# Linear attention with a gate: which semaphores TensorE waits for ahead of its values and state products

## The diff under test

At the values product (L750) TensorE waited for the hand-back of each of the four banks of masked scores; now it waits for the last of the four. In the first tile of a block it waited, ahead of the state product, for five banks that values pass through; now for the last hand-back of values alone. The wait on `o_lo` ahead of the numerator, which repeats one that stood ahead of the output projection of the tile before, is gone. The step before is passed along so that the counts can be worked out. Products, their order and all other engines are as they were.

```diff
-    def __init__(self, i, off, parts, base):
-        self.i, self.off, self.parts, self.base = i, off, parts, base
+    def __init__(self, i, off, parts, base, prev=None):
+        self.i, self.off, self.parts, self.base, self.prev = i, off, parts, base, prev
...
         def from_state(st, c):
 
-            pe.wait_ge(o_lo.handle, o_lo.at(st.lin(TPB, st.off, c)))
             if first_tile(st, c):
                 return
...
         def from_tile(st, c):
 
-            for u in scores_of(c):
-                if c:
-                    pe.wait_ge(free[st.bank(u)].handle, st.freed(u))
-                else:
-                    pe.wait_ge(free[BANK[u]].handle, st.before(BANK[u]) + CREDIT)
+            masked_last = scores_of(c)[-1]
+            if c:
+                pe.wait_ge(free[st.bank(masked_last)].handle, st.freed(masked_last))
+            else:
+                pe.wait_ge(free[BANK[masked_last]].handle, st.prev.freed(masked_last))
...
                     if c == 0:
-                        for k in banks_of("V"):
-                            pe.wait_ge(free[k].handle, free[k].at(st.before(k)))
+                        values_last = ("V", (TPB - 1, 1))
+                        pe.wait_ge(free[BANK[values_last]].handle, st.prev.freed(values_last))
```

More of the change, by code:

```diff
@@ L464, in run @@
         after_first()
-        body(Step(0, -1, ("proj", "turn"), base_m1))
+        st = Step(0, -1, ("proj", "turn"), base_m1)
+        body(st)
         for t in range(n_blocks - 2):
-            body(Step(0, t, ALL, base_at(t)))
+            st = Step(0, t, ALL, base_at(t), st)
+            body(st)
         t = n_blocks - 2
-        body(Step(0, t, ("attn", "proj"), base_at(t)))
-        body(Step(0, t + 1, ("attn",), [a + b for a, b in zip(base_at(t), per_bank(("attn", "proj")))]))
+        st = Step(0, t, ("attn", "proj"), base_at(t), st)
+        body(st)
+        body(Step(0, t + 1, ("attn",), [a + b for a, b in zip(base_at(t), per_bank(("attn", "proj")))], st))
     def kv_before(st, c, each=1):
```

## The computation

```python
qp = phi(proj(Wq, bq))            # phi(y) = elu(y) + 1
kp = phi(proj(Wk, bk))
v = proj(Wv, bv)
def step(carry, inp):             # over the tokens of a sequence
    kv, ksum = carry
    kt, vt, qt = inp
    kv = kv + jnp.einsum('bhd,bhe->bhde', kt, vt)
    ksum = ksum + kt
    num = jnp.einsum('bhd,bhde->bhe', qt, kv)
    den = jnp.einsum('bhd,bhd->bh', qt, ksum)[..., None] + EPS
    return ((kv, ksum), num / den)
...
x = x + (out @ Wo.T + bo)
```

## Baseline

| what | value |
|---|---|
| time, median of 3 runs | 1939.05 us (1938.36 to 1940.44) |
| the profiled execution's own time | 1939.27 us |
| its span | 1937.6 us |
| TensorE products busy (PE) | 1904.0 us, 98% of the span |
| TensorE weight loads busy (PEld) | 1671.4 us, 86% |
| VectorE busy (DVE) | 1586.2 us, 82% |
| ScalarE busy (ACT) | 664.3 us, 34% |
| GpSimd busy (POOL) | 891.4 us, 46% |
| granted TensorE clock, mean | 0.997 |

### Its profile

The page is one execution under the profiler, slowest core; times in us unless marked ns, Lnnn a source line. Parts: engine busy times, 40 slices in busy tenths (PEclk is TensorE's granted clock), DMA queues, the critical chain, the costliest instruction groups (busy, mean ns, idle before and its releaser), DMA issues. The chain is left out here.

```text
span 1937.6 us, 60626 instructions
## 1 busy us (share of the span) xinstructions
PE 1904.0 (98%) x25412; PEld 1671.4 (86%) x25412; DVE 1586.2 (82%) x3379; ACT 664.3 (34%) x1297; POOL 891.4 (46%) x979
## 2 busy tenths in 40 slices
PE   7999999999999999999999999999999999999997
PEld 6788888888888888888888888888888888888886
DVE  6878878887879888778878987887788897878787
ACT  4333333333333233333333333333332333323331
POOL 4355443455443554534554445545345544355422
PEclk9999999999999999999999999999999999999998
DMA  6343234433343432333423334323433334333222
GB/s 202 94 133 106 92 111 125 127 110 104 100 127 110 128 118 74 127 121 115 122 99 105 116 111 138 113 85 111 132 116 116 98 96 129 113 126 119 75 72 84
DMA packets 171202, 218.03 MB, mean 113 GB/s; under 512 B 24369, under 2 KB 85809, under 8 KB 170929
## 3 DMA queue, kind: packets, MB, share of 16 engines
q1 hardware_dynamic: 168528, 213.59, 34.7%
q10 hardware_dynamic: 2400, 0.55, 0.1%
HBM read 151.02 MB, written 63.04 MB: 110 GB/s over the span
## 5 line engine op out<-in xcount | busy, mean ns | idle before, releaser
L1258 POOL TENSOR_TENSOR k_sum<-k_sum,q_raw 128x512 f32<-128x512 f32 x128 | 165.0, 1290 | 556.2 <-DVE q_raw L933 556.2
L836 ACT ACTIVATE e_tmp<-ring,bias_n 128x512 f32<-128x512 f32 x256 | 176.1, 688 | 509.9 <-PE ring L651 506.8
L922 DVE TENSOR_TENSOR s_mask<-ring,causal 128x512 f32<-128x512 f32 x512 | 314.9, 678 | 0.0
L669 PE MATMUL ring<-wv_hi,xt_hi 128*128 128x260 f32 x1024 | 299.3, 292 | 0.0
L669 PE MATMUL ring<-wo_hi,o_hi 128*128 128x260 f32 x1024 | 287.8, 282 | 1.2 <-ACT o_hi L886 1.0
L669 PE MATMUL ring<-wv_lo,xt_hi 128*128 128x260 f32 x1024 | 288.8, 282 | 0.0
L669 PE MATMUL ring<-wv_hi,xt_lo 128*128 128x260 f32 x1024 | 288.8, 282 | 0.0
L669 PE MATMUL ring<-wo_lo,o_hi 128*128 128x260 f32 x1024 | 288.4, 282 | 0.0
L669 PE MATMUL ring<-wo_hi,o_lo 128*128 128x260 f32 x1024 | 287.3, 284 | 0.9 <-DVE o_lo L1170 0.9
L886 ACT ACTIVATE o_hi<-num_ps 128x512 fp32r<-128x512 f32 x128 | 76.4, 597 | 475.0 <-PE num_ps L750 474.9
L651 PE MATMUL ring<-xt_hi,wk_hi 128*128 128x512 f32 x512 | 207.9, 406 | 5.2 <-DVE xt_lo L998 3.2
(11 more groups left out here) (140 smaller groups left out, 4060.3 us busy)
## 6 DMA issues: line engine op xcount, KB each, us to landing
x_tok<-in_x SPq DMA_DIRECT2D x128, 256.0 KB, 3.7
res<-in_x SPq DMA_DIRECT2D x128, 256.0 KB, 2.8
out<-res SPq DMA_DIRECT2D x128, 256.0 KB, 2.1
x_in<-in_x_t SPq DMA_DIRECT2D x124, 256.0 KB, 4.6
keys_turned<-k_turned SPq DMA_DIRECT2D x112, 256.0 KB, 2.0
k_tok<-keys_turned SPq DMA_DIRECT2D x448, 64.0 KB, 2.0
x_rows<-moments_rows SPq DMA_DIRECT2D x31, 512.0 KB, 3.7
k_t<-in_wk_t SPq DMA_DIRECT2D x4, 256.0 KB, 8.3
```

What stands on the lines that cost most here:

```text
L669: mm = pe.matmul(bank[:, 0:HW], rows[a](k), w[b][:, k, h, :], start=n == 0, stop=n == 3 * KD - 1)
L836: act.activation(e_tmp[:, m], bank, ACT.Relu, bias=bias_n[:, m, g:g + 1], scale=-1.0).then_inc(phi_relu.handle, 1)
L922: dve.tensor_tensor(s_mask[:, j], ring[:, st.bank(u)].rearrange("p (g t) -> p g t", g=KD), repeat(causal, KD), ALU.mult).then_inc(free[st. ...
L1258: pool.tensor_tensor(k_sum[:, g], k_sum[:, g], q_raw[:, g], ALU.mult).then_inc(prod.handle, 1)
```

## Measured

About level: a run takes 0.31% less time than it did.

| | before | after |
|---|---|---|
| time, median of 8 runs each | 1938.70 us (1937.29 to 1941.82) | 1933.01 us (1931.69 to 1938.17) |
| ratio to before, 95% interval | | 0.9969 (0.9960 to 0.9978) |
| the profiled execution's own time | 1939.27 us | 1938.17 us |
| its span | 1937.6 us | 1936.4 us |

The kernel became 5.7 us faster by the medians, and the interval of the ratio stands for 4 to 8 us. The profiled execution of after is the slowest of its eight, so its span is of less use than its rows.

A forecast was written before the change was run, and what follows sets the result against it. The prediction took TensorE, busy 98% of the span, to set the time. A gain of 0.068 us in each of 112 tiles makes 7.6 us, taken as 6.5, for 1932.5 us, range 1929.5 to 1939.6.

The forecast's parts named there:

- Where the gain lies: From the state product (L763) to the values product (L750): a pause of about 0.10 us with four waits in it.
- What was priced at nothing: Waits ahead of L736, on o_lo and five banks: a change of shape covers them, pauses 0.35 and 0.37 us, no gain.
- The size of one wait: At the values product (L750): four waits share 0.09 us evenly, 0.022 us each; three fewer give back 0.068 us.
- The strongest way to the other side: At L750: pause fixed whatever the number of waits, time stays at 1939.0 us; chance of within 0.2% was 0.37.

## Afterwards

### Why the prediction was right, and which size in it was off

Three groups of 32 products follow each other in a tile: queries by the carried state (L736 of the kernel before), the state product (keys by values, L763) and the values product (masked scores by values, L750). A separate semaphore instruction is one that TensorE's sequencer has ahead of a product to carry waits. The main cause of the 5.7 us is that the two separate semaphore instructions between the state product and the values product went, and with them a pause that fell from 101 to 12 ns in 112 tiles.

**What bounds the kernel.** The forecast rested on TensorE setting the time and on everything it waits for at the touched places being done long before, so that only the price of passing a wait counts. That held. PE is busy 98% of the span before and after. With all four waits kept, and three of them only moved ahead of the queries' product with the state, the kernel took 1933.55 us against 1940.57, ratio 0.9962 (0.9949 to 0.9976), the same gain as from dropping waits. So the gain does not come from an earlier release; the price was that of the waits' own instructions at that place.

**Where the gain lies.** The forecast put all of it between the state product and the values product, which have the same tile shape. That held. Going from four waits to one there, and nothing else, gave 1930.66 us against 1940.22, ratio 0.9956 (0.9943 to 0.9969). In the traces of before and after, the pause from the last start of the one group to the first of the other fell from 101 to 12 ns in 112 tiles, from 11.29 to 1.34 us in all.

**What was priced at nothing.** The repeated wait on `o_lo` and the five banks of values were said to cost no time, since a change of tile shape stands there and its pause was the same for two waits as for seven. That held: without these waits alone the kernel took 1940.93 us against 1940.57, ratio 1.0003 (0.9994 to 1.0012), and the steps to the queries' product with the state stayed at 210 and 318 ns from start to start. The Trainium skill says that a change of tiling mode drains TensorE (TensorEngine Tiling (Array Packing), Key Properties). The traces agree so far: ahead of the three groups a change of shape goes with a step of 199, 210 or 318 ns, whatever number of waits was tried there, and from the state product to the values product, without a change of shape, it is 12 ns once the two separate instructions are gone.

**The size of one wait was wrong.** The forecast shared the 0.09 us of the pause evenly among four waits, 0.022 us each, so that three fewer would give 0.068 us. That term of the sum was mis-sized: there is no such price for a wait. Four waits were two separate semaphore instructions of 51 ns and one wait on the first weight load of the values product. The first separate instruction ran 86 ns ahead of the last weight load of the state product and added no pause; the second started 25 ns behind it, and the weight load of the values product came only 75 ns after that. With two or three waits, one separate instruction, the pause was gone; with eight waits, four separate instructions, it was 313 ns, two more spacings of 105 to 106 ns. So the whole 89 ns fell away, not 68.

**Why the sum came out near all the same.** 112 x 0.089 = 10.0 us came back at the pause. But the values product got 21 ns longer from its first start to its last, 808 to 829 ns, which is 112 x 0.021 = 2.4 us: its first four products had started 7 ns apart behind the pause, and now start 10 to 17 ns apart, and in the later groups of four the last still starts 21 ns later than it did. The net is 89 - 21 = 68 ns in a tile, 7.6 us in all, and this is by luck the very figure of the even share: one term too small and one left out made up for each other. From the 7.6 the forecast went down to 6.5 us; the medians say 5.7, with an interval of 4 to 8 us. Two consecutive blocks without a wait of over 0.45 us took 117.91 us before and 117.50 after, and 16 such pairs make 6.5 us, an estimate from these rows. That the wider starts come from products of the state product still running in parts of the array is an idea that no run tested.

**The strongest way to the other side,** a pause that is fixed whatever the number of waits, did not hold: the same place showed pauses of 12, 101 and 313 ns with one, four and eight waits, and with eight the kernel took 1971.06 us against 1940.57.

**Open.** With two and with three waits the pause is gone, yet the times were 1938.39 us against 1940.22 and 1937.12 us against 1940.57, both a ratio of 0.9984, and not the 0.996 of one wait. So a single separate instruction went with a loss of some 0.2% that the pause does not show. The profile with two waits has 5 us more of longer waits for VectorE and for transfers than the one with one wait; whether the separate instruction brings them about was not settled. With eight waits 5 of the 30.5 us are likewise not in the pause.

### What to carry to other kernels

Count the separate semaphore instructions ahead of a group of products, not the waits: here a first one added no pause, as it ran ahead of the last weight loads, and each further one cost 0.1 us between two groups of short products with the same tile shape. With a single one left the time still stayed 0.2% above that with none, so leave one wait where that is possible. Where the waits can't be dropped, those that already hold can stand ahead of a group at which the tile shape changes; that gave the same gain here as dropping them. When one producer hands back in a fixed order, one wait for its last hand-back says as much as four.

### What the runs showed of the hardware that was not expected

- A separate semaphore instruction on TensorE's sequencer is listed with 51 ns, but the next one starts 105 to 111 ns after it, and in the tiles without a state product even four of them vanish in the 199 ns of the change of shape: there the first starts 188 ns ahead of the last weight load before the change and the last 137 ns behind it, and the values product starts no later in 15 of these 16 tiles.
- A pause ahead of a group went with a shorter group, 808 ns for 32 products behind pauses of 101 and 313 ns against 829 behind 12 ns, so that taking away 89 ns of pause gave back 68.
